# Two-stage cross attention in fp32 by split parts: reordered sums, closings and products in the loop over pairs

## What was changed

On TensorE, `delta` and `theta_product` make the products with the high part of their right-hand operand first and wait for its low part only afterwards; in pair 0 the first v product goes ahead of the scores. On ScalarE, `v_sums` goes behind the two exponentials and `keep_join`, and two copies of Gram cross blocks go ahead of a high part of x1. On VectorE, `weigh_sums` goes behind the second row maximum, `pT_part(0)` ahead of a low part of vo, the second `gram_squares` ahead of the low parts of x1 of the second batch, and `join_side` of tT ahead of the two `gram_close`. The products are the same in number and size.

```diff
--- before.py
+++ after.py
@@ -514,9 +514,16 @@
                 mm.then_inc(wg_done, 1)
                 product(bank[WG_BIAS_BANK][:, 0:L], lambda _: gb_parts, lambda _: ww_parts, 1).then_inc(wg_done, 1)
 
-            def delta(b, lt):
-                product(bank[DELTA_BANK[b][lt]][:], lambda k: cut(pT, every, b, lt * KS + k, every),
-                        lambda k: cut(vo, every, b, k, every), KS).then_inc(delta_done, 1)
+            def delta(b, lt, low_rows=None):
+                at = bank[DELTA_BANK[b][lt]][:]
+                for k in range(KS):
+                    for n, p_part in enumerate(pT):
+                        pe.matmul(at, p_part[:, b, lt * KS + k], vo[0][:, b, k], start=(k == 0 and n == 0), stop=False)
+                if low_rows is not None:
+                    pe.wait_ge(vo_lo, low_rows)
+                for k in range(KS):
+                    mm = pe.matmul(at, pT[0][:, b, lt * KS + k], vo[1][:, b, k], start=False, stop=(k == KS - 1))
+                mm.then_inc(delta_done, 1)
 
             def w_g_phi(batches, to_bank=T1_BANK):
                 for n, b in enumerate(batches):
@@ -529,11 +536,14 @@
                     mm.then_inc(t1_done, 1)
 
             def theta_product(dst, b, at, rows_split):
-                def x1_row(k):
+                for k in range(KL):
+                    pe.wait_ge(x1_hi, rows_split[k])
+                    for n, w_part in enumerate(theta_w):
+                        pe.matmul(dst, w_part[:, k], x1[0][:, b, k, at], start=(k == 0 and n == 0), stop=False)
+                for k in range(KL):
                     pe.wait_ge(x1_lo, rows_split[k])
-                    return cut(x1, every, b, k, at)
-
-                product(dst, lambda k: cut(theta_w, every, k, every), x1_row, KL).then_inc(theta_done, 1)
+                    mm = pe.matmul(dst, theta_w[0][:, k], x1[1][:, b, k, at], start=False, stop=(k == KL - 1))
+                mm.then_inc(theta_done, 1)
 
             def theta_rows(b, rows_split, to_banks=THETA_BANK):
                 theta_product(bank[to_banks[b]][:], b, every, rows_split)
@@ -583,6 +593,9 @@
 
             def pair(p, first=False, last=False):
                 two, four = counts(pe, p, 2, [0, 1, 2, 3, 4]), counts(pe, p, 4, range(-2, 9))
+                if first:
+                    pe.wait_ge(tT_lo, 1)
+                    v_product(M1, VO_CHAIN, opens=True)
                 pe.wait_ge(tT_lo, four[4])
                 pe.wait_ge(xT_lo, two[1])
                 scores(0)
@@ -590,7 +603,7 @@
                 scores(1)
                 if not first:
                     pe.wait_ge(out_made, four[-2])
-                v_product(M1, VO_CHAIN, opens=True)
+                    v_product(M1, VO_CHAIN, opens=True)
                 if first:
                     pe.wait_ge(gram_read, 1)
                     pe.wait_ge(ov_sum_lo, 2)
@@ -619,13 +632,12 @@
                     w_g_phi([0] if last else [0, 1])
                 pe.wait_ge(probs_made, two[2])
                 pe.wait_ge(pT_lo, two[1])
-                pe.wait_ge(vo_lo, four[2])
+                pe.wait_ge(vo_hi, two[2] if first else four[4])
                 for lt in range(KL):
-                    delta(0, lt)
-                pe.wait_ge(vo_lo, four[4])
+                    delta(0, lt, four[2])
                 pe.wait_ge(pT_lo, two[2])
                 for lt in range(KL):
-                    delta(1, lt)
+                    delta(1, lt, four[4])
                 if last:
                     theta_rows(0, [four[1], four[2]], LAST_THETA_BANK)
                     pe.wait_ge(t1_made, two[1])
@@ -1000,7 +1012,6 @@
                     return
                 if not last:
                     c_sums(loads[16], kept=p)
-                v_sums()
                 exp(0)
                 if not last:
                     xT_part(0, loads[32])
@@ -1009,6 +1020,7 @@
                 if not last:
                     xT_part(1, loads[32])
                 keep_join(vo_side, VO_JOIN, vo_done, seven[2], vo_copied)
+                v_sums()
                 u_part()
                 if not last:
                     cT_part(0, loads[32], seven[1])
@@ -1029,10 +1041,10 @@
                 for lt in range(KL):
                     x1_part(0, lt)
                 mix_part(N2C, four[6])
+                cross_copy(0, 0, four[5])
+                cross_copy(0, 1, four[6])
                 x1_part(1, 0)
-                cross_copy(0, 0, four[5])
                 x1_part(1, 1)
-                cross_copy(0, 1, four[6])
                 cross_copy(1, 0, four[7])
                 cross_copy(1, 1, four[8])
                 mix_part(T3, four[7])
@@ -1425,10 +1437,10 @@
                 if first:
                     first_order()
                     return
-                weigh_sums(loads[16])
                 row_maxima(0)
                 turn_squares(0)
                 row_maxima(1)
+                weigh_sums(loads[16])
                 turn_squares(1)
                 for b in range(2):
                     invert_sums(b)
@@ -1442,8 +1454,8 @@
                 u_part()
                 if not last:
                     cT_part(0, two[3])
+                pT_part(0)
                 vo_part(0, HALF[0], in_halves(VO_SEED), four[1])
-                pT_part(0)
                 vo_part(0, HALF[1], in_halves(VO_CHAIN), four[4])
                 vo_part(1, HALF[1], vo_side, four[2])
                 vo_part(1, HALF[0], in_halves(VO_JOIN), four[3])
@@ -1463,19 +1475,19 @@
                 lo(mix, mix_hi, four[5], (every, T1), mix_raw[:, T1], mix_lo)
                 x1_rows(1)
                 gram_squares(0, [four[5], four[6]], two[3])
+                lo(mix, mix_hi, four[6], (every, N2C), mix_raw[:, N2C], mix_lo)
+                gram_squares(1, [four[7], four[8]], two[4])
                 for lt in range(KL):
                     x1_part(1, lt)
-                lo(mix, mix_hi, four[6], (every, N2C), mix_raw[:, N2C], mix_lo)
-                gram_squares(1, [four[7], four[8]], two[4])
                 t1_part(0)
                 t1_part(1)
                 theta_part(0)
                 join(tT_side, TT_JOIN, TT_CHAIN, tT_done, seven[10], two[4], tT_copied, tT_joined)
                 tT_part(UPPER, 0, in_halves(TT_SEED), four[5])
                 theta_part(1)
+                join_side(tT_side, TT_CHAIN, tT_done, seven[12], tT_joined)
                 for b in range(2):
                     gram_close(b, landed[32 * BLOCKS], two[b + 3])
-                join_side(tT_side, TT_CHAIN, tT_done, seven[12], tT_joined)
                 for b in range(2):
                     gram_part(b, two[b + 3])
                 out_rows(0, 0)
```

## The computation

```python
# stage 0: L = S = 256, H = 512
q, k, v = x @ w_q.T, ctx @ w_k.T, ctx @ w_v.T
probs = softmax(q @ k.T / sqrt(512))
x1 = x + alpha * (probs @ v) @ w_o.T
# stage 1: 1x1 convolutions over 256 channels, CI = 128, N = 512
g = g_w @ ctx + g_b;  phi = phi_w @ ctx + phi_b;  theta = theta_w @ x1 + theta_b
W = theta.T @ phi / 512
y = (W @ g.T).T
out = batchnorm(w_w @ y + w_b) + x1
```

## The kernel as it stood

| what | value |
|---|---|
| time, median of 3 runs | 397.84 us (397.75 to 399.14) |
| profiled execution: its time, its span | 400.07 us, 398.5 us |
| TensorE (PE) busy | 379.8 us, 95% |
| VectorE (DVE) busy | 342.3 us, 86% |
| ScalarE (ACT) busy | 238.8 us, 60% |
| GpSimd (POOL) busy | 78.6 us, 20% |
| granted TensorE clock | 1.00 in every stretch |
| chain that ended last | DVE 51%, PE 13%, issue 12%, DMA 10%, ACT 7% |

### One profiled run, no edit

One profiled execution on the slowest core, in us unless ns is written; L12 is line 12 of the kernel. 1 busy time (PEld: TensorE's weight loads), 2 busy tenths in 40 slices (PEclk: granted clock), 3 DMA queues, 4 the chain that ended last, 5 costly groups with the idle time before them and its releaser, 6 DMA issues.

```text
span 398.5 us, 7417 instructions
## 1 busy us (share of the span) xinstructions
PE 379.8 (95%) x2513; PEld 345.3 (87%) x2513; DVE 342.3 (86%) x623; ACT 238.8 (60%) x502; POOL 78.6 (20%) x63
## 2 busy tenths in 40 slices
PE   8999899989899999989999999999999899999985
PEld 5889898879889889979989889898989799898974
DVE  5799979998898879979899879989799779988586
ACT  4779947845665567635755566636765557634353
POOL 0046641425002040024002050024102050020000
PEclk9999999999999999999999999999999999999999
DMA  7994267476444853476435854367425864043523
GB/s 222 378 261 152 79 187 255 147 246 245 138 122 150 303 182 119 132 216 252 146 86 171 310 188 132 121 189 283 149 81 171 292 214 132 8 124 133 158 81 106
DMA packets 58638, 70.35 MB, mean 177 GB/s; under 512 B 5248, under 2 KB 48512, under 8 KB 55680
## 3 DMA queue, kind: packets, MB, share of 16 engines
q1 hardware_dynamic: 56752, 67.41, 52.0%
q10 hardware_dynamic: 1872, 2.75, 2.2%
HBM read 51.26 MB, written 18.89 MB: 176 GB/s over the span
## 4 chain that ended last, share of the span: by engine, by line
DVE 51%; PE 13%; issue 12%; DMA 10%; ACT 7%; SPq 5%; DVEq 1%; ACTq 0%
DVE vo_lo L1065 8%; DMA gram_blocks<-gram_moved 5%; PE bank L455 5%; SPq L271 5%; DVE xb L1326 4%; DVE xb L1294 4%; DVE rows_moved L1219 4%; DVE t_sides L1130 3%; DVE gram_blocks L1141 3%; DVE xT_lo L1065 2%; DVE c_sides L1065 2%; ACT probs L864 2%; DVE gram_lo L1065 2%; PE bank L473 2%; DVE pT_lo L1257 2%
## 5 line engine op out<-in xcount | busy, mean ns | idle before, releaser
L1509 POOL TENSOR_TENSOR mix_lo<-c_raw,mix_hi 128x512 fp32r<-128x512 f32 x18 | 23.9, 1344 | 174.5 <-DVE mix_lo L1065 148.6
L473 PE MATMUL bank<-mix_hi,qk_hi 128*128 128x256 f32 x128 | 37.0, 289 | 5.4 <-DVE probs L1126 4.6
L473 PE MATMUL bank<-ov_hi,mix_hi 128*128 128x256 f32 x128 | 36.8, 288 | 4.1 <-ACT bank L785 4.1
L1505 POOL TENSOR_TENSOR c_raw<-cT_raw 128x512 f32<-128x512 f32 x16 | 21.9, 1366 | 94.3 <-ACT c_raw L766 75.7
L493 PE MATMUL bank<-t_sides,xT_hi 128*128 128x256 f32 x128 | 36.9, 288 | 1.1 <-DVE t_sides L1130 1.1
L475 PE MATMUL bank<-mix_hi,qk_lo 128*128 128x256 f32 x128 | 36.2, 283 | 0.0
L495 PE MATMUL bank<-t_sides,xT_lo 128*128 128x256 f32 x128 | 36.2, 283 | 0.0
L494 PE MATMUL bank<-t_sides,xT_hi 128*128 128x256 f32 x128 | 36.2, 283 | 0.0
L474 PE MATMUL bank<-ov_lo,mix_hi 128*128 128x256 f32 x128 | 36.2, 283 | 0.0
L475 PE MATMUL bank<-ov_hi,mix_lo 128*128 128x256 f32 x128 | 36.2, 283 | 0.0
L474 PE MATMUL bank<-mix_lo,qk_hi 128*128 128x256 f32 x128 | 36.2, 283 | 0.0
(11 more groups left out here) (195 smaller groups left out, 1290.5 us busy)
## 6 DMA issues: line engine op xcount, KB each, us to landing
cT_raw<-ctx_t SPq DMA_DIRECT2D x8, 1024.0 KB, 4.9
xT_raw<-x_t SPq DMA_DIRECT2D x8, 1024.0 KB, 8.1
xb<-x SPq DMA_DIRECT2D x16, 512.0 KB, 3.9
c_raw<-ctx_n SPq DMA_DIRECT2D x7, 1024.0 KB, 6.7
out<-xb SPq DMA_DIRECT2D x14, 512.0 KB, 2.8
gram_moved<-gram_blocks SPq DMA_DIRECT2D x16, 256.0 KB, 2.4
gram_blocks<-gram_moved SPq DMA_DIRECT2D x64, 64.0 KB, 2.2
moved<-blocks SPq DMA_DIRECT2D x16, 256.0 KB, 2.5
```

The source lines that it names most:

```text
L473: pe.matmul(at, ahi, bhi, start=(opens and n == 0 and kt == 0), stop=False, skip_group_check=True)
L1505: pool.tensor_tensor(mix_raw[:, n], one, other, op).then_inc(mix_made, 1)
L1509: pool.tensor_tensor(mix[1][:, n], mix_raw[:, n], mix[0][:, n].bitcast(F32), ALU.subtract).then_inc(mix_lo, 1)
```

## On the chip

The kernel now needs 2.4% less time.

The changed kernel takes 388.87 us (median of 4 runs, 388.12 to 389.12), against 398.49 us for the kernel before (4 runs, 397.75 to 399.21). The ratio is 0.9755 with a 95% interval of 0.9727 to 0.9783: 9.6 us faster. The forecast was 392.0 us, with a range of 389.0 to 396.0. The two profiled executions, on which the readings of the traces rest, took 400.07 and 388.64 us. The first lies above all four runs timed here, so the 11.4 us between the traces are 1.8 us more than the measured gain.

A forecast was written before the change was run, and what follows sets the result against it. TensorE, busy 95% of the span, was the bound, so only its holes could be won: 3.6 + 2.3 + 0.5 + 0.4 = 6.8 us, less 1 us, about 6 us. Predicted 392.0 us, between 389.0 and 396.0.

The forecast's parts named there:

- The copy of the v chain: TensorE's v chain waits for ScalarE's copy of its bank; weighing later brings it 0.5 us sooner, winning 2.3 us.
- High parts first: In delta and theta on TensorE, taking high parts before low parts takes away little, perhaps 0.5 us.
- The v product ahead of the first scores: In the first pair, a v product fills part of TensorE's 1.1 us wait for tT: up to 0.8, taken as 0.4 us.
- New waits: Allowance of 1 us, taken off the summed gains, for new waits behind VectorE.
- The feared way to the slower side: Weighing delays VectorE up to 2 us before the second turning; products wait 1.2 us in seven pairs: 400 us; slower 0.04.
- the first hole: M4 of TensorE's t chain waits for VectorE's side sum behind the closings; 0.6 us won in each of six pairs, 3.6 us.

## Afterwards

### Why the forecast was right in direction and too small

**The main cause of the gain.** In the kernel before, the eight fetches that bring the turned Gram squares back (64 KB each) were issued 5.2 to 8.7 us after the start of each pair's t chain, the seven products that make tT for the next pair. In the middle of them, at 7.41 us, ScalarE's queue sent its own fetch of the context sums, spread to 128 partitions. The first four landed in 1.9 to 2.2 us, the four beside or behind it in 2.7 to 4.2 us. The last landed about 12.2 us after the start, VectorE stood idle for it 0.95 to 2.04 us in each of six pairs (8.1 us in all), and the last addition of tT, the low parts of tT and the next scores stood behind. The changed kernel turns the second squares 1.7 us sooner, so that its last fetch goes out at 6.9 us, half a microsecond ahead of ScalarE's, and all eight land in 1.9 to 2.2 us, the last at 8.9 us. VectorE no longer waits. Turning the squares sooner, alone in the kernel before, gave 391.41 us against 400.03 us. That the meeting of the transfers is the cause, and not the earlier turning as such, is shown by three runs: with ScalarE's fetch of the sums moved to 2 us and nothing else changed the kernel took 390.82 us against 399.76 us; with the squares turned 1.2 us sooner but their last fetch issued at 7.43 us, level with ScalarE's, it took 399.43 us against 400.26 us, and that last fetch took 4.9 to 6.1 us in the five pairs in which a load of 1 MB followed it by 0.5 us, and 3.7 us in the one without. With the same order of the squares and the fetch of the sums at 2 us the last fetch took about 2 us, and the kernel 393.35 us against 399.76 us. The loads of 1 MB behind the fetches are not the main cause: with them held back until the squares had landed the kernel took 397.71 us against 399.76 us.

The Trainium skill, "DMA: Bandwidth & Descriptors", section "Queues, rings and completion order", says that each DMA engine takes turns between the queues that have work for it, packet by packet, and takes up what one queue's ring holds in order. The runs agree with the first half: a fetch on ScalarE's queue lengthened fetches on the other queue, one of them issued 0.2 us ahead of it. With the second half they agree in part: holding back the 1 MB loads queued behind the fetches left the last four at 3.3 to 3.6 us in the pair looked at (3.1 to 3.5 us before), but where the last fetch went out level with ScalarE's, a load behind it on its own queue went with 4.9 to 6.1 us in place of 3.7 us. The turns themselves are seen in no trace here.

**The step that failed.** The prediction named the right wait, M4 of the t chain waiting for the addition on VectorE, and sized it at 3.6 us over six pairs. It read the cause from the order of instructions: the addition stands behind a closing that waits for its squares, so move the addition. It counted the squares' earlier turning (1.3 us) as a help to that, and asked only for the 4.6 us of waiting that the profile lists at M4, 0.6 us in each of six pairs. The term that was mis-sized is this one. Measured on the traces, the stretches from M3 through M4 won 6.1 us (14.18 + 9.17 to 8.59 + 8.64 us), 5.6 of it from M3 to M4, and the second output and the first scores another 0.7 us: 6.8 us in place of 3.6. Moving the addition alone gave 399.03 us against 400.03 us, ratio 0.9968 (0.9935 to 1.0002): M4 no longer waited, but the product behind it, the second output and the v chain of the next pair waited instead. The squares turned 1.7 us sooner came back 3.3 us sooner, since the last four fetches also took 1.0 to 1.6 us less each. With the squares turned sooner, the addition's new place gave nothing that can be seen (391.14 and 391.41 us). The question that was not put to the trace is why the landing took 3.2 us for half of eight equal transfers.

**The copy of the v chain.** Forecast 2.3 us from weighing the sums later; from the start of M5 to that of M6 TensorE won 2.7 us over six pairs. Mechanism and size were about right. Alone, in the kernel before, this edit took 395.93 us against 400.03 us and won 3.6 us at this place; in the full change this stretch stayed 1.0 us longer (11.0 and 10.0 us over six pairs). That is the scaling of the first row maxima (128x2), which runs beside GpSimd's sums: it took 5.3 us over six pairs in the full change, 4.3 us with the weighing moved alone and 3.3 us in the kernel before, while the one behind the second maxima took 0.17 us each time. In each of these 18 pairs it ended 0.02 to 0.03 us behind the end of the GpSimd sum that was running when it started. The two in the pair shown:

```profile
182.63 0.80 DVE L1248 TENSOR_SCALAR neg_max<-row_max 128x2 f32<-128x2 f32 x1
```

```profile
182.11 1.29 POOL L1517 TENSOR_TENSOR c_raw<-cT_raw 128x512 f32<-128x512 f32 x1
```

**High parts first.** Forecast 0.5 us; the stretches of the products with u and the first delta won 1.6 us over six pairs in the full change. In the kernel before the same edit alone won nothing (400.26 us on both sides): 1.2 of its 1.6 us came back at the second theta and M7. So it seems to be kept only where the rest of the pair follows TensorE, which the prediction did not say; no run took it out of the full change.

**The v product ahead of the first scores.** Forecast 0.4 us, measured nothing: the t and v chains ran up to 1.8 us sooner, but VectorE waited 0.9 us for x from memory and its next two low parts took 3.09 us in place of 2.39 us beside GpSimd, so that the weighing began at 71.3 us before and 71.4 us after, and TensorE waited 1.5 us for the combined weights in place of 0.3 us. Setup and pair 0 took 91.9 us before and 92.0 us after. This is read from the traces; no run undid it.

**New waits.** 1 us was set aside for waits behind VectorE. Nothing of that size came in the loop, whose pairs 2 to 6 took 43.3 to 43.7 us each in place of 44.4 to 46.3 us; the longer scaling beside GpSimd (2.0 us more than in the kernel before) is already within the 2.7 us of the v chain. The feared way to the slower side, the weighing delaying the second turning of squares, did not happen: the weighing went from 1.95 to 0.76 us in the pair shown and filled time in which VectorE waited for the exponentials.

In sum, on the traces: 6.8 us (M3 through the scores) in place of 3.6, 2.7 in place of 2.3, 1.6 in place of 0.5, 0 in place of 0.4, and nothing further lost in place of 1 us. That is 11.1 us against the forecast's 5.8, of which the timed runs show 9.6. The median lies 0.1 us below the fast end of the range, and two of the four runs lie inside it (389.09 and 389.12 us), so missing the range is a close thing; the first hole at nearly twice its size is not.

### What to carry to other kernels

When equal transfers of one burst land at two speeds, look for what another queue issued between them before reordering the compute behind them: here moving one small fetch of another engine by 5 us, without touching TensorE or VectorE, gave the kernel before the whole gain of turning the squares sooner (390.82 us, ratio 0.9791, beside 0.9792). An instruction moved ahead of a waiting one wins only if the wait itself ends sooner, or if what still stands behind it has slack; otherwise the wait comes back one consumer later. And small gains in front of an engine that is not yet the limit (high parts first: nothing alone, 1.6 us in the trace of the full change) are worth their size only after the limit has been moved.

### What the runs showed of the hardware that was not expected

- A 64 KB fetch takes 1.8 to 2.3 us from issue to landing in a quiet stretch, and 2.7 to 4.2 us when it is issued 0.2 us ahead of another queue's broadcast of the sums or up to 1.2 us behind it (four of eight fetches, six pairs). Issued level with that broadcast it took 3.7 us in the pair without a load of 1 MB behind it, and 4.9 to 6.1 us in the five pairs with a load 0.5 us behind; how much is the broadcast's and how much the load's there is known from that one pair only. Issued 0.5 us ahead of the broadcast it took 1.9 to 2.1 us.
- Kernels in which the transfers meet also vary more: the kernel before ranged from 397.35 to 402.52 us in one comparison (13 runs), the same kernel with the fetch of the sums moved from 390.74 to 391.85 us (4 runs). That the meeting makes the time uneven is likely, as the last square landed 11.8 to 12.9 us after the start of the t chain in one trace and 10.5 to 10.6 us in the other, but the counts of runs are unequal.
- VectorE's product of two operands in SBUF, 128x256, takes 0.41 to 0.43 us by itself and, in the kernel before, a median of 1.27 us beside GpSimd's sums, which take 1.3 to 1.5 us each; just by being moved out of that stretch the weighing became three times as short. Even a scaling of 128x2, 0.17 us by itself, takes 0.54 to 1.11 us there and ends 0.02 to 0.03 us behind GpSimd's instruction. The Trainium skill, "SBUF — State Buffer", section "SBUF: two separate sides", says that the port pair shared by VectorE and GpSimd, which a VectorE instruction with two inputs in SBUF needs, is held by one of them for a whole instruction while the other is blocked; the median of 1.27 us, close to the length of one GpSimd sum, agrees with it.
